# Two graph attention layers on 8192 nodes: the order of flags, copies, transposes and DMA issues changed at both ends of layer one

## The chip, the cores and the metric

The kernel runs on one core of a Trainium2 chip. The metric is the device time of one execution in microseconds. TensorE (PE in the profile) multiplies, VectorE (DVE) and ScalarE (ACT) compute elementwise, GpSimd (POOL) does small jobs, SyncE (SP) issues nearly all DMAs. Each engine works through its own list in order; a wait on a semaphore holds everything behind it on that engine.

## What is computed

```python
def layer0(x, adj, W, b_W, a_vec, b_a):          # N = 8192 nodes, D = 128
    h = x @ W.T + b_W
    e = (h @ a_vec[:D])[:, None] + (h @ a_vec[D:])[None, :] + b_a[0]
    e = where(e > 0, e, 0.2 * e)
    return softmax(where(adj > 0, e, -9e15), axis=1) @ h
def layer1(x, adj, W_fc, b_fc, w_att, b_att):
    H = x @ W_fc + b_fc
    s = (H @ w_att[:D])[:, None] + (H @ w_att[D:])[None, :] + b_att
    return softmax(where(adj > 0, s, -1e9), axis=1) @ H
x = layernorm(x + layer0(x, adj, ...), axis=-1)
x = layernorm(x + layer1(x, adj, ...), axis=-1)
```

`adj` is an int32 matrix of 8192 x 8192, 256 MB, and is read once.

## The kernel before

Rows are taken 128 at a time: 64 tiles. The exponential of a leaky relu takes one of two forms according to the sign of its argument, and each form is a product of a row factor and a column factor. So a tile of layer one is two sums over the 8192 columns, one over the edges with a positive argument (`wts_pos`) and one over the others (`wts_neg`). The weights are float16 in a high and a low half; the masks of edges are bits that TensorE reads as fp8. A tile is 64 steps of two matmuls (L1152).

**The way of a tile t to its masks.** SyncE loads the rows of adj in four quarters q (`feed(q, t)`, L311) into `adj_in`, which has one buffer a quarter; a feed waits until ScalarE has converted the same quarter of the tile before. ScalarE makes from each quarter a byte of presence (`make_present`, L466) and, for quarters 2 and 3, a sign of the argument (`make_signs`, L476). VectorE makes the same flag for quarters 0 and 1 (`make_branch`, L667) and joins flags and presence (`make_edges_low`, `make_edges_high`), then packs four columns into a byte (`make_codes`, L692). `edges` has one buffer, so the signs and the branch flags of tile t wait for the codes of tile t-1. SyncE turns the codes with a DMA transpose (`turn_words`, L321) and stores the result for layer two (`store_words`). VectorE unpacks the words into masks (`make_masks`, L798); two buffers.

**The way of a tile from its sums.** ScalarE copies and scales the sums (`copy_acc`, L501), VectorE folds them, adds the residual and takes mean and variance (`fold_tile`, L818), GpSimd makes the inverse deviation, VectorE normalises (`normalise`, L845). The new rows are turned on TensorE (`transpose_x1`, L1159), copied by ScalarE (`copy_x1T`, L510), multiplied with layer two's matrix (`make_h1`, L1163), finished on VectorE (`finish_h1`, L852) and stored by SyncE (`store_xh`, L336). The transpose and the product stand as jobs between steps of a later tile's multiply: `(8, job)` runs after the ninth step. The copy stands in ScalarE's list.

**The ends.** While the weights of layer one are made in eight groups of eight column tiles (loop over `n`, L881 on VectorE, L544 on ScalarE), flags of tiles 1 to 3 are made beside them (`flags_beside`), and TensorE does shares of tiles 0 and 1 (L1206 on). At the other end the weights of layer two are made in eight groups (`high_first`, L580, on ScalarE, `low1`, L951, on VectorE) beside tiles 62 and 63. In layer two a tile is 64 matmuls. Its words come back from DRAM; VectorE joins the two bits (`join_words1`) and unpacks them (`unpack1`). The first three tiles share groups (L1245), the others run one by one (`multiply1`, L1259).

The order of every list is written out by hand, in a function `iteration(n)` of each engine and a prologue.

Of the kernel before, what the change touches and what calls it, by code (L numbers as in the profile page):

```python
# [38 lines left out]
def build_two_layer_gat(nc, x, adj, w0, w0t, b0_col, b0, a12, ba, w1, b1, watt, packer, eye, out):  # L39
# [57 lines left out]
    with ctx:  # L97
# [195 lines left out]
        def _(sp):  # L293
# [63 lines left out]
            def iteration(n, u=0, fed=True, turned=True, stored=True):  # L357
                if stored:
                    store_words(n + 1, u)
                if n == 3:  # L360
                    store_xh(0)
                if n >= 2:
                    residual(n, u)
                if fed:
                    feed(0, n + 4, u)
                    feed(1, n + 4, u)
                if turned:
                    turn_words(n + 2, u)
                if fed:
                    feed(2, n + 4, u)  # L370
                    feed(3, n + 4, u)
# [73 lines left out]
        def _(act):  # L445
# [80 lines left out]
            def hi_halves(n):  # L526
# [16 lines left out]
                ((P_, 0, 3), (P_, 1, 3)), ((S_, 2, 3), (P_, 2, 3)))  # L543
            for n in range(NG):  # L544
# [7 lines left out]
                for make, q, tile in flags_beside[n]:  # L552
                    make(q, tile)
            make_signs(3, 3)
            make_present(3, 3)
            act.wait_ge(rows_out, 1)


            def iteration(n, u=0, last=False):
                copy_acc(n - 1, u)  # L560
                if n == 3:
                    copy_x1T(0)
                if n >= 4:
                    copy_x1T(n - 2, u)
                if not last:
                    make_present(0, n + 3, u)
                    if n == 3:
                        copy_x1T(1)
                    make_present(1, n + 3, u)
                    make_signs(2, n + 3, u)  # L570
# [32 lines left out]
            act.wait_ge(words_turned[1], 16 * JH)  # L603
            high_first(2)
            iteration(TILES - 2, last=True)
# [3 lines left out]
            high_first(5)  # L609
            copy_x1T(TILES - 2)  # L610
            high_first(6)
# [28 lines left out]
        def _(dve):  # L640
# [240 lines left out]
            for n in range(NG):  # L881
# [8 lines left out]
                if n in (1, 3, 6):  # L890
                    if n > 1:
                        make_edges_high(n // 3)
                        make_codes(n // 3)
                    make_branch(1 + n // 3)
                if n in (2, 4, 7):
                    make_edges_low((2, 4, 7).index(n) + 1)
# [72 lines left out]
            def iteration(n, u=0, masked=True, coded=True, branched=True, beside=(), after=()):  # L969
# [7 lines left out]
                if coded:  # L977
# [3 lines left out]
                          16 * (u + (n - 1) // 2 + 1), stats_made)  # L981
                for job in after:
# [62 lines left out]
            def iteration1(t, b, nth, nth_w, last=False, older=True):  # L1045
                if not last and (not isinstance(t, int) or t > 1):
                    join_words1(t + 1, 1 - b, nth_w)
                    unpack1(t + 1, 1 - b, older=not isinstance(t, int) or t > 2)
                fold_tile(fold1, t - 1, 1 - b, k1[:, 0:1], acc1_copied, x1_landed[1 - b], 16 * nth, stats1)
                normalise(t - 1, 1 - b, rstd1, out_made, out_stored[1 - b], 16 * (nth - 1) if older else None)  # L1050

            for b in range(2):
                dve.wait_ge(xh_stored[b], 16 * JH)
            iteration1(1, 1, 1, 32, older=False)
            iteration1(2, 0, 1, 32, older=False)
# [38 lines left out]
        def _(pe):  # L1094
# [78 lines left out]
            def iteration(n, u=0):  # L1173
                t, b = 2 * u + n, n % 2
                jobs = []
                if n == 3:
# [124 lines left out]
```

## Time and profile before

| what | us |
|---|---|
| runs | 1506.62, 1506.41, 1502.74; median 1506.41 |
| the profiled execution | 1503.16, its span 1501.4 |
| busy in the span: TensorE / VectorE / ScalarE / GpSimd | 1443.8 / 1223.4 / 924.8 / 257.3 |
| mean granted clock of TensorE | 0.983 of full speed |
| ScalarE, start to start: a conversion or a sign pass of a quarter / a copy of sums / a copy of turned rows / eight products and a high half | 1.9 / 0.7 / 0.2 / 3.4 |
| VectorE, start to start: branch flags / low edges / upper edges and codes / fold / masks of a tile / finish of a block | 2.3 / 1.2 / 3.2 / 2.7 / 2.7 / 0.55 |

Durations in the lower two lines are from one start to the next on that engine's timeline, which is a little less than the length shown for one instruction, since an instruction starts before the one ahead of it has ended. The rows further down are as the profile prints them: a start, a length, engine, line, operation, `out<-in` and, in square brackets, the idle time ahead of it with what ended it. PEclk is the granted clock of TensorE: 1.00 is full speed, 0.50 half.

### The profile page before, as it was taken

The page shows a single profiled execution, that of the slowest core. Times are in us where ns is not written, and L with a number is a line of the kernel's source. Part 1 is how long each engine was busy: PE and PEld are TensorE (multiplying, and loading weights), DVE is VectorE, ACT ScalarE, POOL GpSimd, SP SyncE. Part 2 cuts the span into 40 slices and gives each one's busy share as a digit, 9 for nine tenths or more (in the row PEclk, how much of TensorE's full clock was granted, in tenths as well). Part 3 has the DMA queues.
Part 4 walks back from the last instruction along what each step waited for, and adds up shares of the span by engine and source line. Part 5 has one row for each costly group of instructions (what it writes and reads, how often), then busy time and mean ns, then how long its engine had stood idle before and what let it go on. Part 6 is the DMA issues. An engine that isn't in the chain of part 4 may idle for free.

```text
span 1501.4 us, 36363 instructions
## 1 busy us (share of the span) xinstructions
PE 1443.8 (96%) x12874; PEld 1269.5 (85%) x12874; DVE 1223.4 (81%) x2796; ACT 924.8 (62%) x853; POOL 257.3 (17%) x327
## 2 busy tenths in 40 slices
PE   8677999999999999999999999999899999999998
PEld 7556888888888888888888888887788888888887
DVE  5988889888888888888988888976777777777775
ACT  6998889888888888888988888852000010001000
POOL 0002212212212122221221212211101000100010
PEclk9888999999999999999999999999999999999999
DMA  8469999999999999999999999951121121111110
GB/s 294 171 235 335 312 348 347 333 345 342 339 344 336 345 329 353 336 346 330 350 335 342 322 363 323 309 150 47 56 59 54 54 59 53 54 54 59 53 53 24
DMA packets 173626, 348.85 MB, mean 232 GB/s; under 512 B 78752, under 2 KB 124448, under 8 KB 140832
## 3 DMA queue, kind: packets, MB, share of 16 engines
q1 hardware_dynamic: 172592, 348.24, 71.2%
q10 hardware_dynamic: 1008, 0.26, 0.1%
q8 instruction: 16, 0.26, 0.1%
q14 instruction: 10, 0.08, 0.0%
HBM read 302.32 MB, written 29.36 MB: 221 GB/s over the span
## 4 chain that ended last, share of the span: by engine, by line
PE 89%; DVE 5%; ACT 3%; DMA 1%; issue 1%; POOL 0%; ACTq 0%; SPq 0%; DVEq 0%; POOLq 0%
PE psum L1152 56%; PE psum L1239 30%; ACT present L473 1%; PE psum L1167 1%; PE psum L1120 1%; ACT edges L481 1%; DVE masks L787 1%; DMA words<-codes 1%; PE psum L1161 0%; DMA b_sb<-in_b_col 0%; DMA adj_in<-xh_dram 0%; PE psum L1108 0%; DVE edges L697 0%; DVE scratch L264 0%; DVE edges L688 0%
## 5 line engine op out<-in xcount | busy, mean ns | idle before, releaser
L1152 PE MATMUL psum<-wts_neg,masks 128*128 128x258 f16 x3968 | 883.1, 274 | 0.0
L1152 PE MATMUL psum<-wts_pos,masks 128*128 128x258 f16 x3968 | 883.0, 273 | 0.0
L473 ACT ACTIVATE present<-adj_in,sig_bias 128x2048 fp8e3<-128x2048 int32 x256 | 503.9, 1991 | 0.0
L1152 PEld LDWEIGHTS psum<-wts_pos,masks 128*128 128x128 fp8e4 x3968 | 387.4, 98 | 50.2
L1152 PEld LDWEIGHTS psum<-wts_neg,masks 128*128 128x128 fp8e4 x3968 | 386.2, 97 | 51.1
L1239 PE MATMUL psum<-s_row,masks 128*128 128x258 f16 x3584 | 413.9, 274 | 6.0 <-DVE masks L787 6.0
L1239 PEld LDWEIGHTS psum<-s_row,masks 128*128 128x128 fp8e4 x3584 | 350.5, 98 | 59.0 <-issue 6.2
L1068 POOL TENSOR_TENSOR veps<-mv,eps 128x1 f32<-128x1 f32 x128 | 152.2, 1189 | 1157.0 <-DVE mv L843 1157.0
L787 DVE TENSOR_SCALAR masks<-words 128x1024 uint16<-128x1024 uint16 x768 | 269.2, 420 | 86.6 <-DMA words<-codes 36.7
L481 ACT ACTIVATE edges<-s_row,neg_thr 128x2048 int8<-128x2048 f32 x128 | 255.1, 1994 | 50.0 <-DVE codes L702 50.0
L630 ACT ACTIVATE acc<-psum,scale_first 128x258 f32<-128x258 f32 x64 | 30.5, 477 | 408.1 <-PE psum L1239 408.1
L671 DVE TENSOR_SCALAR edges<-s_row,thr 128x4096 uint8<-128x4096 f32 x63 | 148.1, 2351 | 0.1
L849 DVE TENSOR_SCALAR scratch<-scratch,mv,rstd 128x128 f32<-128x128 f32 x128 | 53.3, 417 | 72.3 <-POOL rstd L1070 70.2
L697 DVE SCALAR_TENSOR_TENSOR edges<-edges 128x1024 uint32<-128x1024 uint32 x64 | 78.5, 1226 | 6.6
L960 DVE SCALAR_TENSOR_TENSOR words<-present 128x1024 uint16<-128x1024 uint16 x64 | 78.1, 1220 | 1.3
L688 DVE SCALAR_TENSOR_TENSOR edges<-edges,present 128x1024 uint32<-128x1024 uint32 x64 | 77.9, 1217 | 0.6 <-ACT present L473 0.6
L680 DVE TENSOR_TENSOR edges<-present,edges 128x1024 uint32<-128x1024 uint32 x64 | 77.6, 1213 | 0.0
L1070 POOL TENSOR_TENSOR rstd<-veps,minus_half 128x1 f32<-128x1 f32 x128 | 72.0, 562 | 10.0
L1239 PE MATMUL psum<-wts_neg,masks 128*128 128x258 f16 x512 | 67.3, 273 | 0.0
L829 DVE TENSOR_TENSOR scratch<-acc 128x258 f32<-128x258 f32 x128 | 53.8, 421 | 15.4 <-ACT acc L631 10.6
L1202 PE MATMUL psum<-wts_neg,masks 128*128 128x258 f16 x128 | 35.2, 312 | 22.6 <-DVE masks L787 11.4
L1239 PEld LDWEIGHTS psum<-wts_neg,masks 128*128 128x128 fp8e4 x512 | 49.9, 98 | 7.3
(146 smaller groups left out, 883.7 us busy)
## 6 DMA issues: line engine op xcount, KB each, us to landing
adj_in<-in_adj SPq DMA_DIRECT2D x256, 1024.0 KB, 6.6
words_dram<-words SPq DMA_DIRECT2D x64, 256.0 KB, 5.7
present<-words_dram SPq DMA_DIRECT2D x64, 256.0 KB, 2.6
xh_dram<-scratch SPq DMA_DIRECT2D x64, 128.0 KB, 5.9
masks<-in_x SPq DMA_DIRECT2D x16, 256.0 KB, 4.6
x_res<-in_x SPq DMA_DIRECT2D x64, 64.0 KB, 5.3
x_res<-xh_dram SPq DMA_DIRECT2D x64, 64.0 KB, 1.7
out<-scratch SPq DMA_DIRECT2D x64, 64.0 KB, 1.6
```

What stands on the lines that cost most here:

```text
L473: nc.scalar.activation(present[:, q, :].bitcast(FLAG), adj_in[:, q, :], ACT.Sigmoid, bias=sig_bias[:, 0:1], scale=64.0, saturate=False).th ...
L481: nc.scalar.activation(edges[:, q, :].bitcast(I8), s2_row[:, q * CH:(q + 1) * CH], ACT.Sign, bias=neg_thr[:, ds(t, 1)]).then_inc(signs_mad ...
L671: nc.vector.tensor_scalar(edges[:, 0:2, :].rearrange("p q c -> p (q c)"), s2_row[:, 0:2 * CH], thr[:, ds(t, 1)], NEG_BYTE, ALU.is_gt, ALU. ...
L680: nc.vector.tensor_tensor(to, present[:, 0:2, :].rearrange("p q c -> p (q c)").bitcast(U32), to, ALU.bitwise_and).then_inc(edges_low, 1)
L688: nc.vector.scalar_tensor_tensor(to, to, POS_BITS, present[:, 2:4, :].rearrange("p q c -> p (q c)").bitcast(U32), ALU.bitwise_xor, ALU.bit ...
L697: nc.vector.scalar_tensor_tensor(of[:, 0], of[:, 1], 2, of[:, 0], ALU.logical_shift_left, ALU.bitwise_or).then_inc(pairs_made, 1)
L787: return nc.vector.tensor_scalar(dst[:, QK * q:QK * (q + 1)].rearrange("p k i -> p (k i)").bitcast(U16), src.rearrange("p k i -> p (k i)") ...
L960: nc.vector.scalar_tensor_tensor(flat, words_in[:, b, :], 1, words_in[:, b, :], ALU.logical_shift_right, ALU.bitwise_or).then_inc(any_made, 1)
L1068: nc.gpsimd.tensor_tensor(veps[:, :], mv[:, b, 1:2], eps[:, :], ALU.add).then_inc(veps_s, 1)
L1070: nc.gpsimd.tensor_tensor(rstd[:, b:b + 1], veps[:, :], minus_half[:, :], ALU.pow).then_inc(done, 1)
L1152: last = nc.tensor.matmul(acc_ps[b][kind][:, 0:COLS], stationary(masks[:, b, kind], j), wts[:, j, :], start=(n == 0), stop=(n == TILES - 1))
L1239: done = nc.tensor.matmul(to[:, 0:COLS], stationary(mask, j), wts[:, j, :], start=(j == GJ * first), stop=(j == GJ * last + GJ - 1))
```

## The change

Nothing is computed otherwise; instructions change places.

- VectorE: branch flags and low edges of tile 3 leave the loop over weight groups (n = 6 and 7) and go into iteration 1, behind the masks of tile 2; upper edges and codes of tile 3 go behind the fold of tile 0.
- ScalarE: of tile 3, the sign pass and the conversion of quarter 2 leave the last weight group. Behind the weights now stand: sign pass 2, the copy of tile 0's sums, conversion 2, sign pass and conversion 3. The copy of tile 1's sums goes behind two conversions of tile 4. The copies of turned rows of blocks 0, 1, 2 go to other places in iterations 2, 3, 4.
- TensorE: the transpose of block 0 goes from tile 3 to the end of tile 2, that of block 1 and both products of blocks 1 and 2 later in tiles 3 and 4. At the start of layer two the last transpose, product and maximum each go one group later.
- SyncE: the codes of tiles 3 and 4 are turned ahead of the first two feeds of the iteration; the first store of a row block goes behind them.
- End of layer one: ScalarE's copies of iteration 62 go ahead of `high_first(2)`, `high_first(6)` ahead of a copy. VectorE's join and unpack of tile 3 of layer two go ahead of the folds of tiles 0 and 1.

```diff
             def iteration(n, u=0, fed=True, turned=True, stored=True):       # SyncE
                 if stored:
                     store_words(n + 1, u)
-                if n == 3:
-                    store_xh(0)
                 if n >= 2:
                     residual(n, u)
+                if n <= 2:
+                    turn_words(n + 2, u)
                 if fed:
                     feed(0, n + 4, u)
                     feed(1, n + 4, u)
-                if turned:
+                if turned and n > 2:
                     turn_words(n + 2, u)
+                if n == 3:
+                    store_xh(0)
                 if fed:
                     feed(2, n + 4, u)
                     feed(3, n + 4, u)
...
-                ((P_, 0, 3), (P_, 1, 3)), ((S_, 2, 3), (P_, 2, 3)))
+                ((P_, 0, 3), (P_, 1, 3)), ())
...
+            act.wait_ge(rows_out, 1)
+            make_signs(2, 3)
+            copy_acc(0)
+            make_present(2, 3)
             make_signs(3, 3)
             make_present(3, 3)
-            act.wait_ge(rows_out, 1)
             def iteration(n, u=0, last=False):
-                copy_acc(n - 1, u)
-                if n == 3:
-                    copy_x1T(0)
-                if n >= 4:
+                if n >= 3:
+                    copy_acc(n - 1, u)
+                if n >= 5:
                     copy_x1T(n - 2, u)
                 if not last:
                     make_present(0, n + 3, u)
+                    make_present(1, n + 3, u)
+                    if n == 1:
+                        copy_acc(1)
+                    if n in (2, 4):
+                        copy_x1T(n - 2)
+                    make_signs(2, n + 3, u)
                     if n == 3:
                         copy_x1T(1)
-                    make_present(1, n + 3, u)
-                    make_signs(2, n + 3, u)
                     make_present(2, n + 3, u)
...
+            iteration(TILES - 2, last=True)
             high_first(2)
-            iteration(TILES - 2, last=True)
             high_first(3)
             high_first(4)
             iteration(TILES - 1, last=True)
             high_first(5)
+            high_first(6)
             copy_x1T(TILES - 2)
-            high_first(6)
...
-                if n in (1, 3, 6):
-                    if n > 1:
-                        make_edges_high(n // 3)
-                        make_codes(n // 3)
+                if n in (3, 6):
+                    make_edges_high(n // 3)
+                    make_codes(n // 3)
+                if n in (1, 3):
                     make_branch(1 + n // 3)
-                if n in (2, 4, 7):
-                    make_edges_low((2, 4, 7).index(n) + 1)
+                if n in (2, 4):
+                    make_edges_low(n // 2)
...
+                if n == 1:
+                    make_branch(3)
+                    make_edges_low(3)
-                if coded:
+                if coded and n > 1:
                     make_edges_high(n + 2, u)
                     make_codes(n + 2, u)
                 fold_tile(fold, t - 1, 1 - n % 2, cst[:, 5:6], acc_copied, x_res_landed[(n - 1) % 2],
                           16 * (u + (n - 1) // 2 + 1), stats_made)
+                if n == 1:
+                    make_edges_high(3)
+                    make_codes(3)
...
-                if not last and (not isinstance(t, int) or t > 1):
+                if not last and (not isinstance(t, int) or t > 2):
                     join_words1(t + 1, 1 - b, nth_w)
-                    unpack1(t + 1, 1 - b, older=not isinstance(t, int) or t > 2)
+                    unpack1(t + 1, 1 - b, older=True)
...
+            join_words1(3, 1, 32)
+            unpack1(3, 1)
             for b in range(2):
                 dve.wait_ge(xh_stored[b], 16 * JH)
-            iteration1(1, 1, 1, 32, older=False)
-            iteration1(2, 0, 1, 32, older=False)
+            iteration1(1, 1, 1, None, older=False)
+            iteration1(2, 0, 1, None, older=False)
...
+                if n == 2:
+                    jobs.append((52, lambda: transpose_x1(0, 0)))
                 if n == 3:
-                    jobs += [(2, lambda: transpose_x1(0, 0)), (8, lambda: make_h1(0, older=False)),
-                             (16, lambda: transpose_x1(1, 1)), (30, lambda: make_h1(1))]
+                    jobs += [(8, lambda: make_h1(0, older=False)), (36, lambda: transpose_x1(1, 1)),
+                             (56, lambda: make_h1(1))]
                 if n >= 4:
-                    jobs += [(6, lambda: transpose_x1(t - 2, b)), (24, lambda: make_h1(t - 2))]
+                    at = (24, 44) if n == 4 else (6, 24)
+                    jobs += [(at[0], lambda: transpose_x1(t - 2, b)), (at[1], lambda: make_h1(t - 2))]
...
-            between = {(0, 6): lambda: transpose_x1(TILES - 1, 1), (1, 1): lambda: make_h1(TILES - 1),
-                       (1, 3): lambda: turn_top(2), (2, 3): add_mean}
+            between = {(1, 0): lambda: transpose_x1(TILES - 1, 1), (1, 2): lambda: make_h1(TILES - 1),
+                       (1, 4): lambda: turn_top(2), (2, 3): add_mean}
```

In the diff the parts follow one another as in the file: SyncE, ScalarE (from `flags_beside`), VectorE (from `if n in (1, 3, 6)`), TensorE (from `jobs.append`).

## Rows read from the trace of the kernel before

**Rows 1.** Windows: busy of PE, PEld, DVE, ACT, POOL, then PEclk, DMA share, GB/s.
```profile
140.20:146.00 5.80, 5.80 (x27) 4.25 (x28) 5.63 (x13) 3.16 (x3) 1.37 (x1) 0.50 0.93 283
200.00:950.00 750.00, 750.00 (x6813) 664.58 (x6811) 655.16 (x1353) 654.95 (x467) 170.80 (x156) 1.00 1.03 341
1001.30:1030.00 28.70, 28.69 (x259) 25.40 (x260) 22.23 (x62) 15.77 (x42) 7.00 (x7) 1.00 0.31 96
```
**Rows 2.** Timeline of PE, 79 to 141 us.
```profile
79.33 0.37 PE L1202 MATMUL psum<-wts_neg,masks 128*128 128x258 f16 x1 [5.14 <-DVE wts_neg L280]
...
101.27 0.27 PE L1202 MATMUL psum<-wts_neg,masks 128*128 128x258 f16 x1 [0.99 <-DVE wts_neg L280]
...
114.13 0.27 PE L1152 MATMUL psum<-wts_neg,masks 128*128 128x258 f16 x1
...
140.14 0.80 PE L1167 MATMUL psum<-w_sb,rep 128*128 128x128 f32 x2 [9.66 <-ACT rep L512]
```
**Rows 3.** Waits of PE over the span: total us, times, longest.
```profile
PE psum L1167 <- ACT rep L512: 12.5, 2, 9.7
...
PE psum L1161 <- DVE scratch L849: 1.5, 1, 1.5
```
**Rows 4.** Timeline of PE, 997 to 1075 us.
```profile
1001.31 0.49 PE L1167 MATMUL psum<-w_sb,rep 128*128 128x128 f32 x2 [2.85 <-ACT rep L512]
...
1054.94 1.45 PE L1239 MATMUL psum<-s_row,masks 128*128 128x258 f16 x6 [5.98 <-DVE masks L787]
...
1064.95 6.42 PE L1239 MATMUL psum<-s_row,masks 128*128 128x258 f16 x56
```
**Rows 5.** Timeline of DVE, 96 to 146 us.
```profile
96.34 2.35 DVE L671 TENSOR_SCALAR edges<-s_row,thr 128x4096 uint8<-128x4096 f32 x1
...
101.03 1.22 DVE L680 TENSOR_TENSOR edges<-present,edges 128x1024 uint32<-128x1024 uint32 x1
...
110.27 0.76 DVE L787 TENSOR_SCALAR masks<-words 128x1024 uint16<-128x1024 uint16 x2 [2.82 <-PE psum L1202]
...
124.84 2.77 DVE L787 TENSOR_SCALAR masks<-words 128x1024 uint16<-128x1024 uint16 x8 [3.41 <-DMA words<-codes]
...
128.11 1.23 DVE L688 SCALAR_TENSOR_TENSOR edges<-edges,present 128x1024 uint32<-128x1024 uint32 x1
...
145.86 0.42 DVE L829 TENSOR_TENSOR scratch<-acc 128x258 f32<-128x258 f32 x1
```
**Rows 6.** Timeline of ACT, 101 to 111 us.
```profile
101.24 1.06 ACT L274 ACTIVATE wts_pos<-scratch 128x1024 f16<-128x1024 f32 x1 [0.30 <-DVE wts_neg L280]
...
103.15 1.99 ACT L481 ACTIVATE edges<-s_row,neg_thr 128x2048 int8<-128x2048 f32 x1
...
110.72 0.46 ACT L506 ACTIVATE acc<-psum,alpha 128x258 f32<-128x258 f32 x1
```
**Rows 7.** Landing of the turns at 96.42 and 115.86; the page's row of feeds.
```profile
DMA to landing us min/median/max: 3.5/3.5/3.5
...
DMA to landing us min/median/max: 9.0/9.0/9.0
...
adj_in<-in_adj SPq DMA_DIRECT2D x256, 1024.0 KB, 6.6
```
**Rows 8.** Timeline of ACT, 996 to 1001 us.
```profile
996.85 2.43 ACT L591 ACTIVATE present<-adj_in,vK 128x128 f32<-128x128 f32 x8
...
1000.28 0.46 ACT L506 ACTIVATE acc<-psum,alpha 128x258 f32<-128x258 f32 x1
```
**Rows 9.** Timeline of DVE, 1048 to 1053 us.
```profile
1048.08 0.43 DVE L829 TENSOR_TENSOR scratch<-acc 128x258 f32<-128x258 f32 x1 [4.99 <-ACT acc L631]
...
1052.11 1.22 DVE L960 SCALAR_TENSOR_TENSOR words<-present 128x1024 uint16<-128x1024 uint16 x1
```
**Rows 10.** Waits of DVE between 150 and 950 us.
```profile
DVE masks L787 <- DMA words<-codes: 32.0, 20, 2.9
DVE masks L787 <- PE psum L1152: 24.6, 28, 2.9
```

## The prediction

> **What bounds the kernel.** I read the waits of TensorE first, then its busy time by stage, then the timelines of each engine around the longest waits. (Durations without a group are those of the table under the profile, from one start to the next.) Between 200 and 950 us TensorE is busy 750 of 750 us at full clock [rows 1]. One tile of layer one is 128 matmuls, 0.11 us apart [rows 2], one transpose and one feature product, 14.4 us; nothing off TensorE can shorten that. What a reordering can win is the time in which TensorE waits, and the time after a long wait in which its clock is at the lower of its two levels, 1.2 and not 2.4 GHz. Four waits touch the edited lines: 12.5 us in two pieces for the copy of the transposed rows (9.66 in tile 3, 2.85 in tile 62), 6.0 for masks in layer two, 1.5 for the last normalised rows [rows 2, 3, 4]; besides, 0.99 for weights at 101.27 [rows 2].
> The clock: after waits of 9.66 and 5.14 us the matmuls restart at the 1.2 GHz level (0.42 us each; 0.50 granted in the 5.8 us from 140.2 [rows 1, 2]), and so after 5.98 us (6 matmuls in 1.45 us [rows 4]). After 2.85 us (1001.31) the granted clock of the next 28.7 us is 1.00 [rows 1, 4]. Those 5.8 us hold 27 matmuls where full speed holds 53: a loss of 2.9 us.
>
> **The end of the weights.** VectorE loses two instructions before the last weights: the flag row of tile 3 (96.34, 2.3 us) and its low edges (101.03, 1.2 us) [rows 5]. The low halves of group 6 then end at 98.8 and not 101.1, so the share that began at 101.27 after 0.99 us idle follows at once. The last group gains only 0.3: ScalarE idled 0.30 us for VectorE at 101.24 and is otherwise full [rows 6]. It need not gain more: TensorE still has 64 matmuls, 7.0 us, before it needs that group. Tile 2 starts 1.15 us earlier, at 112.98 for 114.13 [rows 2].
>
> **What that costs on ScalarE.** Before, signs and conversions of tile 3's upper quarters ran from 103.15 to 110.72, four in 7.57 us, 1.9 each, and the copy of tile 0's sums followed [rows 6]. Now that copy stands after the first of them and must wait for tile 0's last share. VectorE's last quarter of masks waits for the same event, at 110.27 before [rows 5], so 109.1 now. ScalarE, done with one sign at 104.8, sits idle 4.3 us with three instructions queued behind it. From 109.2: copy 0.7, three flags 5.7, end 115.7 (was 110.7); two conversions of tile 4, copy of tile 1, four flags: 3.8 + 0.7 + 7.6, end 127.8. VectorE meanwhile does masks of tile 2 (to 109.8), flag row 2.3, low edges 1.2, the fold of tile 0 2.7, edges and codes of tile 3 3.2: codes at 119.3, against 114.2 before. Five microseconds late.
>
> **The turned words.** SyncE now issues the turn of tile 3's codes before feeds 0 and 1 of tile 5. Before, issued at 115.86 behind two feeds, it took 9.0 us and VectorE began the masks at 124.84 after a wait; a turn with little ahead of it took 3.5 [rows 5, 7]. I take 3.5 to 4.5: words at about 123.3, masks done at 126. Tile 3 is due on TensorE at 112.98 + 14.1 + 0.1 = 127.2, so the 5 us late are hidden with 1 us to spare; by 9.0 us tile 3 would wait 3.8. The two feeds leave at 120.7 and 121.8 rather than 113.5 and 115.4; ScalarE wants their data at 127.8 and 129.7. With the median of 6.6 us for a feed [rows 7] they land at 127.3 and 128.4, 0.5 and 1.3 us in time. Tile 4's turn leaves at 131.1 ahead of tile 6's feeds; its masks are not wanted before 139. The first row-block store moves behind two feeds and tile 5's turn: it lands near 153 instead of 145, which holds VectorE's third normalise about 1.5 us; tile 5's masks have 9 us of room there.
>
> **The row blocks.** The transpose of block 0 goes to the end of tile 2, its product stays after 9 of 64 steps (two matmuls, 0.22 us) of tile 3, due at 127.2 + 2.0 = 129.2. Its copy stands on ScalarE behind two conversions of tile 5, which begin at 127.8: ready at 131.8. So the 9.66 us wait shrinks to about 2.7. From 131.9 TensorE needs 10.9 us to the product of block 1 (after step 57), due at 142.8. Its copy is now queued behind the sign pass of tile 6, and that waits for the codes of tile 5. VectorE's chain to them is the same list as before, from tile 4's upper edges at 128.11 to the fold at 145.86, 17.75 us [rows 5]; it starts when tile 4's last conversion is done, 127.8, and ends at 145.6. Sign pass 1.9, copy 0.3: TensorE resumes at 148.0 after 5.2 us. That is nearest to the 5.14 and 5.98 us waits, so I take the lower clock and 2.9 us. Tile 3 then ends at 148.0 + 0.2 + 7 steps of 0.22 + 2.9 = 152.7. Before: 140.14 + 0.2 + 55 steps of 0.22 + transpose and product 0.3 + 2.9 = 155.7. **Ramp: 3.1 us won.** Bounds: if the clock stays up after 5.2 us, 6.0; if the chain on ScalarE or a feed slips by 3 us, nothing. A lower clock after the first, 2.7 us wait would cost nothing, since it only fills the second.
>
> **Tiles 61 to 63.** The copies of the second-last iteration go ahead of a group of weights of layer two that took ScalarE from 996.85 to 1000.28 [rows 8]. They are then done at 997.9; TensorE reaches the product at 998.3. The wait of 2.85 is gone, 3.0 us start to start. The group ends 0.9 us later and its low half is not due before 1004. ScalarE is now busy until 1008.2, 0.8 past the (earlier) end of tile 62; the chain of the last block has 1.5 us of room for it. **3.0 us**; bounds 2.2 to 3.0. The group moved ahead of the copy of block 62 is done 1.6 us before that copy's transpose.
>
> **The start of layer two.** The last transpose moves behind one more group, 8 matmuls, 0.88 us: of the 1.5 us wait 0.6 stays. **0.9 us**. Product and maximum keep their distance, the last weights keep 4 us of room.
> Tile 3's join and masks move before the fold of tile 0, into 5 us in which VectorE was idle, and so the 5.98 us wait and the lower clock behind it go. What is late next: tile 4's masks. They stand behind two folds with their normalise, 4.03 us each (1048.08 to 1052.11 [rows 9]): start 1056.14, TensorE starts as far behind them as it did behind tile 3's, 2.83 us (1052.11 to 1054.94 [rows 4, 9]), at 1058.97. Tile 3 has ended by 1056.1, so 2.85 us of wait take its place. Before, tile 4 began at 1064.95 [rows 4]. **6.0 us.** Bounds: 3.1 if the clock falls in that wait, 8.8 if it did not exist. The nearest row, 2.85 us at 1001.31, kept the clock. Afterwards VectorE needs 6.9 us a tile and TensorE 7.15, no more waits.
>
> **Sum.** 3.1 + 3.0 + 0.9 + 6.0 = 13.0 us. The profiled execution took 1503.16 (span 1501.4), so 1490.2. The runs shown have median 1506.41, lowest 1502.74: with the profiled one they are two and two, mean 1504.7. I take the change from there: 1491.7.
>
> **Rivals.** (1) *The wait before tile 4 of layer two drops the clock.* For it: it is idle as long as the one at 1001.31, but one row is thin evidence. Price 2.9, time 1494.6. The Trainium skill (TensorE: Matmul & The Clock Gate, What's actually happening) says that the point at which the clock changes differs from run to run; by it a wait of this size could fall either way, and the sum would lie between 1491.7 and 1494.6. No run here shows a repeat. Chance 0.15.
> (2) *The ramp gives nothing*: the copy of block 1 takes the whole place of that of block 0, because a late feed or ScalarE's idle 4.3 us slip tile 5's codes 3 us more: 1494.8. Chance 0.14.
> (3) *The ramp gives more*: the clock survives the 5.2 us wait, or that wait is shorter: 1488.8. Chance 0.15.
> (4) *Slower.* Tile by tile the loop codes, turn, masks, codes is the bound: 2.7 + 3.2 us of VectorE and a turn. At 9.4 us it is 15.3 against 14.4. Before, the 12.6 us lost in tile 3 gave masks a lead of nearly a tile; now about 10 us, gone after 12 tiles, then 0.9 a tile over 46: 41 us, time 1533. It decides from a mean loop of about 14.9 on. Against it: between 150 and 950 us the masks waited 28 times for TensorE itself and 20 for the turn [rows 10], so the loop ran at the pace of TensorE with time left. Chance 0.05.
> (5) *The edits around layer two don't act* (a landing or a semaphore I have not seen holds tile 3's masks and the copies anyway): only the ramp, 1501.6, no measurable change. Chance 0.08.
> The forecast has 0.43. All cases but 4 and 5 are faster by over 0.3% (4.5 us, about what a measurement of this kernel can tell from no change): 0.87; same 0.08; slower 0.05. Range: from 1486 (case 3, counted from the lower runs) to 1499 (cases 1 and 2 together, from the upper); outside stay cases 4 and 5.
>
> **What the profile after would show.** Tile 2 starting near 113.0. ScalarE idle about 4 us near 105, released by TensorE. VectorE's wait for tile 3's words nearly gone, tile 3 on TensorE without a wait near 127. Two waits for the transposed rows, near 129 (2 to 3 us) and 143 (about 5), the second followed by half the clock. No wait in tile 62. In layer two a wait of about 0.6 at the last transpose, none before tile 3, one of 2.8 before tile 4 with the clock at 1.00. It would be wrong if masks of tiles 3 to 8 hold TensorE, if the second wait in tile 3 is much longer than 5 us, or if the wait before tile 4 is followed by the lower clock.

## The result and the profile after

Measured: 1492.79 us median of 6 runs (1490.26 to 1495.03). The kernel before, on the same chip: 1503.18 us median of 6 runs. Ratio 0.9925, 95% interval 0.9910 to 0.9941. That is 10.4 us faster, with the ratio's interval 8.9 to 13.5; forecast were 13.0 us and 1491.7 us. The time lies 1.1 us from the forecast because two misses offset each other: the change gave 2.6 us less than the sum, and the time before, which I had set to 1504.7, is 1503.2 by these runs and by all later ones.

The profiled execution took 1491.71 us (span 1489.9, mean granted clock 0.990; before 1503.16, 1501.4 and 0.983). From L360 on lines have other numbers now: the copy of the transposed rows is L514 (was L512), masks L795 (L787), normalise L857 (L849), the transpose L1177 (L1161), the product L1183 (L1167), layer two's matmuls L1258 (L1239).

The waits of TensorE over the span (us in total, times, longest), which answer to [rows 3], and the same waits in its timeline, which answer to [rows 2, 4]:

```profile
PE psum L1183 <- ACT rep L514: 6.5, 3, 3.4
...
PE psum L1258 <- DVE masks L795: 2.9, 1, 2.9
...
PE psum L1177 <- DVE scratch L857: 2.3, 2, 1.7
```

```profile
133.28 0.49 PE L1183 MATMUL psum<-w_sb,rep 128*128 128x128 f32 x2 [2.47 <-ACT rep L514]
...
149.55 0.49 PE L1183 MATMUL psum<-w_sb,rep 128*128 128x128 f32 x2 [3.44 <-ACT rep L514]
...
170.07 0.33 PE L1177 MATMUL psum<-eye_sb,scratch 128*128 128x128 f32 x1 [1.66 <-DVE scratch L857]
...
996.62 0.38 PE L1183 MATMUL psum<-w_sb,rep 128*128 128x128 f32 x2
...
1027.28 0.30 PE L1177 MATMUL psum<-eye_sb,scratch 128*128 128x128 f32 x1 [0.67 <-DVE scratch L857]
...
1053.52 6.42 PE L1258 MATMUL psum<-s_row,masks 128*128 128x258 f16 x56 [2.89 <-DVE masks L795]
```

There are the two waits in tile 3 (2.47 and 3.44 us for the one of 9.66), none in tile 62 (996.62, before 1001.31 behind 2.85 us), 0.67 for 1.5 at the last transpose, and 2.89 us ahead of tile 4 of layer two, which starts at 1053.52 for 1064.95. Not forecast is the wait at 170.07: a transpose that stands for normalised rows. (The third wait of L1183 is 0.56 us, at 162.19.)

The granted clock is the last column but two; these windows answer to [rows 1]:

```profile
133.30:134.30 1.00, 1.00 (x9) 0.92 (x10) 0.86 (x5) 1.00 (x1) 0.00 (x0) 1.00 0.97 393
134.30:137.70 3.40, 3.40 (x19) 2.40 (x17) 3.14 (x5) 3.40 (x3) 2.19 (x1) 0.51 1.24 299
137.70:146.10 8.40, 8.40 (x76) 7.19 (x74) 7.45 (x20) 7.36 (x6) 1.93 (x3) 1.00 0.97 401
149.50:170.00 20.50, 18.29 (x161) 15.68 (x161) 15.80 (x34) 16.48 (x12) 6.35 (x6) 1.00 1.07 340
1053.50:1062.00 8.50, 8.48 (x76) 7.42 (x77) 6.65 (x22) 0.74 (x2) 0.74 (x2) 1.00 0.21 70
```

The clock went to its lower level (1.2 GHz, 0.51) once, about 1 us after the shorter first wait had ended, and stayed up after the longer second one. In the 3.40 us at that level 16 matmuls started (the 19 of the row count those that reach over an edge of the window) where 31 would have: 15 times 0.11, so 1.7 us lost.

VectorE, to be read against [rows 5], and ScalarE, against [rows 6]:

```profile
120.13 0.69 DVE L710 SCALAR_TENSOR_TENSOR codes<-edges 128x512 uint32<-128x512 uint32 x1
...
125.23 2.77 DVE L795 TENSOR_SCALAR masks<-words 128x1024 uint16<-128x1024 uint16 x8 [0.64 <-DMA words<-codes]
...
147.13 0.42 DVE L837 TENSOR_TENSOR scratch<-acc 128x258 f32<-128x258 f32 x1
...
156.50 0.35 DVE L857 TENSOR_SCALAR scratch<-scratch,mv,rstd 128x128 f32<-128x128 f32 x1 [3.76 <-DMA xh_dram<-scratch]
...
169.54 0.47 DVE L857 TENSOR_SCALAR scratch<-scratch,mv,rstd 128x128 f32<-128x128 f32 x1 [0.18 <-POOL rstd L1086]
```

```profile
110.70 0.48 ACT L508 ACTIVATE acc<-psum,alpha 128x258 f32<-128x258 f32 x1 [4.78 <-PEq L1233]
...
144.57 2.00 ACT L475 ACTIVATE present<-adj_in,sig_bias 128x2048 fp8e3<-128x2048 int32 x1 [0.33 <-DMA adj_in<-in_adj]
...
149.26 0.24 ACT L514 COPY rep<-psum 128x128 f32<-128x128 f32 x1
```

ScalarE's idle time for tile 0's last share is there (4.78 us for 4.3). The last instruction of tile 3's codes starts at 120.13, so they are ready at 120.8, forecast 119.3; 1.0 us of that is the later first share (below). Tile 3's words cost VectorE 0.64 us where it had waited 3.41, and tile 3 starts on TensorE without a wait. The third normalise, at 156.50, stood 3.76 us for the row-block store that the change moved (landed at 156.4, forecast near 153). The chain that ended last goes through that store (start, us, what):

```profile
147.74 3.12 SPq L328
150.91 5.49 DMA xh_dram<-scratch
...
169.54 0.48 DVE scratch L857
170.07 0.33 PE psum L1177
```

One note for comparing traces: the first share of tile 0 started between 66.3 and 69.9 us in the 14 profiles of this study (66.55 before, 67.59 after), ahead of every edit. Below, "from the first share" takes that off. So counted, the transpose in tile 61, near the end of the steady loop, shows what the ramp gained: it stands 913.1 us from the first share before (979.69) and 910.4 after (978.01).

### The profile page after: what moved, and what is told of

The parts are those of the page before. It is cut to its first block, busy times and chain, and to the rows that moved or that the text cites. A ratio compares the mean times of both kernels' runs of the same rounds, so it can differ in the third digit from the quotient of the medians.

```text
span 1489.9 us, 36362 instructions
## 1 busy us (share of the span) xinstructions
PE 1439.9 (97%) x12874; PEld 1267.4 (85%) x12874; DVE 1223.3 (82%) x2796; ACT 923.3 (62%) x853; POOL 256.7 (17%) x327
## 4 chain that ended last, share of the span: by engine, by line
PE 89%; DVE 6%; ACT 1%; issue 1%; DMA 1%; POOL 1%; SPq 0%; ACTq 0%; DVEq 0%; POOLq 0%
PE psum L1168 56%; PE psum L1258 30%; PE psum L1221 1%; PE psum L1183 1%; DVE masks L795 1%; PE psum L1136 1%; ACT present L475 1%; PE psum L1177 0%; DVE scratch L264 0%; DVE edges L679 0%; DMA b_sb<-in_b_col 0%; DVE wts_pos L280 0%; DVE edges L705 0%; POOL veps L1084 0%; PE psum L1124 0%
## 5 line engine op out<-in xcount | busy, mean ns | idle before, releaser
L1258 PE MATMUL psum<-s_row,masks 128*128 128x258 f16 x3584 | 411.1, 273 | 2.9 <-DVE masks L795 2.9
L1258 PEld LDWEIGHTS psum<-s_row,masks 128*128 128x128 fp8e4 x3584 | 349.0, 97 | 54.8 <-issue 3.4
L795 DVE TENSOR_SCALAR masks<-words 128x1024 uint16<-128x1024 uint16 x768 | 269.1, 420 | 74.3 <-DMA words<-codes 34.4
L857 DVE TENSOR_SCALAR scratch<-scratch,mv,rstd 128x128 f32<-128x128 f32 x128 | 53.3, 417 | 74.8 <-POOL rstd L1086 69.0
L1258 PE MATMUL psum<-wts_neg,masks 128*128 128x258 f16 x512 | 67.3, 273 | 0.0
L1258 PEld LDWEIGHTS psum<-wts_neg,masks 128*128 128x128 fp8e4 x512 | 49.9, 98 | 7.3
```

The lines of the kernel that those rows point to most:

```text
L795: return nc.vector.tensor_scalar(dst[:, QK * q:QK * (q + 1)].rearrange("p k i -> p (k i)").bitcast(U16), src.rearrange("p k i -> p (k i)") ...
L1258: done = nc.tensor.matmul(to[:, 0:COLS], stationary(mask, j), wts[:, j, :], start=(j == GJ * first), stop=(j == GJ * last + GJ - 1))
```

## The experiments

All times are medians, with the ratio to the kernel before on the same chip (1503.15 to 1503.22 us there) and its interval; each kernel has one profile. In the cuts of code, `...` stands for lines left out.

**The two halves of the change.** One kernel is the kernel before with only the edits of tiles 61 to 63 and of layer two, below; the other is the changed kernel without them.

```
+            iteration(TILES - 2, last=True)
             high_first(2)
-            iteration(TILES - 2, last=True)
...
+            high_first(6)
             copy_x1T(TILES - 2)
-            high_first(6)
...
+            join_words1(3, 1, 32)
+            unpack1(3, 1)
...
-            between = {(0, 6): lambda: transpose_x1(TILES - 1, 1), (1, 1): lambda: make_h1(TILES - 1),
-                       (1, 3): lambda: turn_top(2), (2, 3): add_mean}
+            between = {(1, 0): lambda: transpose_x1(TILES - 1, 1), (1, 2): lambda: make_h1(TILES - 1),
+                       (1, 4): lambda: turn_top(2), (2, 3): add_mean}
```

> The kernel before with only the edits at the end of layer one and the start of layer two (copies of iteration 62 ahead of a weight group, high_first(6) ahead of a copy, last transpose, product and maximum one group later, join and masks of tile 3 ahead of the folds). Theory 'independent parts': in the two traces these places differ by 3.1 + 0.9 + 5.8 = 9.8 us, so about 1493.4 against 1503.2; the wait of 9.7 us in tile 3 stays, the one in tile 62 is gone, a wait of 2.9 stands before tile 4 of layer two with the clock at 1.00. Rival 'the wait before tile 4 sometimes drops the clock': the same trace or one with half clock after that wait, and then about 1496. Rival 'coupled': the tail's gain needs the ramp's, under 7 us.

> The changed kernel with the edits around layer two undone: only the ramp is changed. Theory: the last block's rows of the traces put the ramp at 1.7 us, 2.7 if the later start of the first share (67.6 for 66.6, ahead of every edit) is chance: 1500.5 to 1501.5 against 1503.2. Rival 'the ramp gives nothing': 1503. Rival 'the ramp was good for 6 us and the tail for less': 1497.

Measured: the end edits alone 1494.15 us (ratio 0.9944, 0.9927 to 0.9961), 9.0 us faster; the ramp edits alone 1501.19 us (0.9990, 0.9980 to 1.0001), 2.0 us, not told apart from nothing. Together 11.0, beside 10.4 measured for the whole. So nearly all of the change is its end. One part of the split is chance, though. In the profile of the end edits alone, the stretch from the transpose in tile 61 (978.70) to the end of the span is 8.1 us shorter than before; another 1.4 us were won ahead of it, in a ramp that was not edited, because behind the 9.71 us wait of tile 3 the lower clock lasted 3.04 us after the restart and not 6.02 (and the first share came 0.4 us later). In the first kernel the wait ahead of tile 4 of layer two is there, and the lower clock behind it (timeline of TensorE, and windows of TensorE alone with its clock):

```profile
1054.22 8.06 PE L1241 MATMUL psum<-s_row,masks 128*128 128x258 f16 x56 [2.90 <-DVE masks L787]
```

```profile
1054.20:1055.10 0.90, 0.88 (x8) 0.95 0.49 184
1055.10:1058.60 3.50, 3.50 (x19) 0.53 0.09 23
1058.60:1062.00 3.40, 3.40 (x32) 1.00 0.37 96
```

A wait of the same length kept the clock in the changed kernel's profile and lost it here.

**The join alone.** The kernel before with one edit, the 6.0 us term of the sum.

```
+            join_words1(3, 1, 32)
+            unpack1(3, 1)
...
-            iteration1(1, 1, 1, 32, older=False)
+            iteration1(1, 1, 1, None, older=False)
...
```

> The kernel before with one edit alone: join and masks of tile 3 of layer two made ahead of the fold of tile 0. By the prediction 6.0 us (5.98 of wait and 2.9 of lower clock, less 2.85 of a new wait before tile 4): 1497.2; 3.1 to 4.3 if the lower clock follows the new wait, 1499 to 1500. Rival: the wait before tile 3 stays, because another landing holds it: 1503.2.

Measured: 1499.11 us (0.9977, 0.9968 to 0.9987), 4.1 us faster. Its trace, three rows of TensorE's timeline and one window with its clock:

```profile
1001.27 0.49 PE L1169 MATMUL psum<-w_sb,rep 128*128 128x128 f32 x2 [2.92 <-ACT rep L512]
...
1035.57 0.38 PE L1169 MATMUL psum<-w_sb,rep 128*128 128x128 f32 x2
...
1060.82 6.42 PE L1241 MATMUL psum<-s_row,masks 128*128 128x258 f16 x56 [2.94 <-DVE masks L787]
```

```profile
1002.27:1003.27 1.00, 1.00 (x7) 0.50 1.01 328
```

From the last product to tile 4 it is 25.25 us, where it was 31.01 before (1033.94 to 1064.95): 5.8 us, as forecast, with the clock kept. What is missing to 5.8 stands in tile 62: there the clock fell behind a 2.92 us wait (0.50 in the last row), where it had stayed up behind 2.85 us before, and from that wait to the last product it is 34.30 us for 32.63. So this profile, 1499.01 us and next to the median, is the 5.8 us less 1.7 of lower clock in a place that the edit doesn't touch. How the other nine executions divide it isn't shown.

**The turn behind the feeds.** The changed kernel with the turns of tiles 3 and 4 in their former place.

```
-                if n <= 2:
-                    turn_words(n + 2, u)
...
-                if turned and n > 2:
+                if turned:
```

> The changed kernel with the turns of the codes of tiles 3 and 4 back behind feeds 0 and 1. Theory A (as the prediction priced it): the turn of tile 3 takes about 9 us instead of 3.5, its masks come 4 to 5 us later, and TensorE waits up to 3 us at tile 3's first matmul; this wait is taken from the 2.5 us wait for the product of block 0, so that the total rises by 1 to 2 us, 1493 to 1495, or by nothing if ScalarE's copy chain moves too. Theory B (late turns are hidden, feeds ahead cure the 0.5 us for which conversions waited for feeds): the total is unchanged or 0.5 us lower, 1492.3.

Measured: 1495.83 us (0.9948, 0.9931 to 0.9965), 3.0 us slower than the changed kernel by medians, with intervals that just overlap. The way is theory A's, the size more than its 1 to 2 us. The transpose in tile 61 is 914.0 us from the first share, for 910.4 in the changed kernel and 913.1 before: in this trace nothing of the ramp's gain is left. VectorE and TensorE in its timelines:

```profile
131.44 2.77 DVE L793 TENSOR_SCALAR masks<-words 128x1024 uint16<-128x1024 uint16 x8 [5.81 <-DMA words<-codes]
```

```profile
134.37 0.37 PE L1166 MATMUL psum<-wts_neg,masks 128*128 128x258 f16 x1 [4.50 <-DVE masks L793]
...
154.88 0.80 PE L1181 MATMUL psum<-w_sb,rep 128*128 128x128 f32 x2 [5.38 <-ACT rep L512]
```

The other ramp edits need the turn ahead: without it tile 3 waits 4.50 us for masks, and every later step is late with it.

**The moved store, and the moved copy.** In one kernel the store of the first row block goes back ahead of the residual, feeds and turn. In the other the copy of tile 0's sums goes behind all flags of tile 3, so that ScalarE doesn't stand with three instructions queued.

```
+                if n == 3:
+                    store_xh(0)
                 if n >= 2:
                     residual(n, u)
...
-                if n == 3:
-                    store_xh(0)
```

```
-            copy_acc(0)
             make_present(2, 3)
             make_signs(3, 3)
             make_present(3, 3)
+            copy_acc(0)
```

> The changed kernel with one move undone: the first store of a row block stands ahead of residual, feeds and turn of SyncE's iteration 3 again. Theory 'the store held the chain': in the changed kernel VectorE's third normalise waits 3.8 us for that store to land, and TensorE then 0.6 and 1.7 us for blocks 2 and 3. All three waits go: 2.2 us, about 1490.6 against 1492.8. Rival 'the upstream pace holds it': VectorE's wait moves to another cause (words or POOL), TensorE's two waits stay, no change. Rival 'feeds late': the feeds of tile 7 go later by the wait for the finished block and the masks of tile 7 are late: slower.

> The changed kernel with the copy of tile 0's sums behind all flags of tile 3 on ScalarE, so that ScalarE no longer idles 4.8 us at 105.9. Theory 'VectorE is the bound there': the codes of tile 3 stay at 120.8, since they stand behind branch flags, low edges and fold on VectorE; the sign pass of tile 4 waits for them, so ScalarE idles later instead; the first copy of turned rows comes 0.8 us earlier, the first wait in tile 3 is 1.7 instead of 2.5 us, total gain at most 1 us: 1492. Rival 'ScalarE's idle time is on the path': everything behind it comes 4.8 us earlier, the first wait in tile 3 goes and the second shrinks to nothing: 1487 to 1489.

Measured: store first 1491.47 us (0.9927, 0.9911 to 0.9944); copy behind 1492.08 us (0.9927, 0.9911 to 0.9944): neither is told apart from the changed kernel by time. In the trace of the first the normalise is at 152.49 without a DMA wait, but VectorE then stands for the turned words of tile 5 instead, and the transpose of block 3 waits 1.12 us:

```profile
156.06 2.77 DVE L795 TENSOR_SCALAR masks<-words 128x1024 uint16<-128x1024 uint16 x8 [1.96 <-DMA words<-codes]
```

```profile
168.24 0.33 PE L1177 MATMUL psum<-eye_sb,scratch 128*128 128x128 f32 x1 [1.12 <-DVE scratch L857]
```

From the first share that transpose is at 100.9 us, for 102.5 in the changed kernel: 1.6 us of 3.76 came through. The 0.56 us wait at 162.19 is gone too: it stood for a copy on ScalarE behind two conversions, and those had waited 2.19 us at 158.10, until VectorE, late by its own wait, had used the bytes before them. In the second kernel ScalarE's 4.78 us idle are gone and reappear in two pieces (2.18 us at 113.23, 1.31 us for VectorE's codes at 119.17); the first wait of tile 3 is 2.04 for 2.47 and the second 3.87 for 3.44. ScalarE's idle time cost nothing: VectorE was the later one.

**Is the copy of block 1 the bound?** Store first, and that copy two conversions earlier on ScalarE.

```
+                    if n == 3:
+                        copy_x1T(1)
                     make_present(0, n + 3, u)
                     make_present(1, n + 3, u)
...
                     make_signs(2, n + 3, u)
-                    if n == 3:
-                        copy_x1T(1)
```

> The changed kernel with the first row-block store back ahead of the feeds and the copy of block 1's transposed rows taken two conversions of tile 6 earlier on ScalarE. Theory A (the third normalise sets when TensorE can go on, because the transpose of block 3 needs it): the second wait of tile 3, 3.43 us, shrinks by up to 3 us, and the wait before the transpose of block 3, 1.1 us with the store back in its place, grows by as much, to about 4; total unchanged, near 1491.5. Theory B (the copies alone set it): the second wait shrinks by 3 us and nothing grows; near 1488.5.

Measured: 1495.60 us (0.9942, 0.9921 to 0.9964), not faster, and by medians 2.8 us slower than the changed kernel and 4.1 slower than store first; the intervals overlap. TensorE's timeline:

```profile
159.54 0.49 PE L1183 MATMUL psum<-w_sb,rep 128*128 128x128 f32 x2 [1.57 <-ACT rep L514]
...
169.95 0.48 PE L1177 MATMUL psum<-eye_sb,scratch 128*128 128x128 f32 x1 [4.20 <-DVE scratch L857]
```

Theory A holds for what sets the pace: the 3.43 us wait went, and 1.57 and 4.20 us came in its place. The total was not unchanged, as it had said. Behind the 4.20 us wait the clock was low (2.6 us lost in this profile), and the transpose of block 3 itself is 1.7 us later from the first share (102.6 for 100.9), because the turned words of tile 5 took 10.4 us to land and not 8.9 and VectorE stood 3.45 us for them and not 1.96. Why this turn took longer is open. What sets the end of the ramp is VectorE's fourth normalise (that of block 3, which the expectation miscounts as the third), not ScalarE's copies.

**Filling the waits.** The same, with TensorE's row-block jobs moved to later steps of the tiles.

```
-                    jobs += [(8, lambda: make_h1(0, older=False)), (36, lambda: transpose_x1(1, 1)),
-                             (56, lambda: make_h1(1))]
+                    jobs += [(28, lambda: make_h1(0, older=False)), (52, lambda: transpose_x1(1, 1)),
+                             (62, lambda: make_h1(1))]
...
-                    at = (24, 44) if n == 4 else (6, 24)
+                    at = (24, 44) if n < 11 else (6, 24)
...
```

> As the kernel with the early copy of block 1, but on TensorE the product of block 0 stands after 28 steps of tile 3, the transpose of block 1 after 52, the product of block 1 after 62, and in tiles 4 to 10 transposes stand after 24 and products after 44 steps. Theory A (TensorE waits because its row-block jobs stand ahead of VectorE's and ScalarE's work, and the matmuls of the tile can fill that time): the 2.5 us wait goes and with it the half clock behind it (1.7 us), the later ones shrink to under 1 us in all, and VectorE's feed-bound chain does not matter: 4 to 6 us less than the changed kernel, 1486 to 1488. Theory B (masks or VectorE's chain are the bound just behind): new waits at the first matmul of tiles 4 to 6 take it back; near 1491.

Measured: 1491.64 us (0.9919, 0.9900 to 0.9937), 1.2 us from the changed kernel, which the intervals don't tell apart, and not the 4 to 6 of theory A. The 2.47 us wait is gone, and the clock is 1.00 from 130 to 142 us, so there the lower clock did come from that wait. Theory B is nearer, though the waits came at transposes and not at first matmuls. Waits of TensorE and of VectorE in its trace (120 to 1000 and 150 to 260 us):

```profile
PE psum L1177 <- DVE scratch L857: 7.3, 3, 3.2
```

```profile
DVE masks L795 <- DMA words<-codes: 9.6, 5, 4.1
```

The last of the three is at 256.40 (3.17 us), in tile 11, the first whose transpose stands early again: TensorE gave time back there.

**The wait ahead of tile 4 of layer two.** The changed kernel; VectorE makes the masks of tile t+2, not t+1, ahead of the fold of tile t-1.

```
-                if not last and (not isinstance(t, int) or t > 2):
-                    join_words1(t + 1, 1 - b, nth_w)
-                    unpack1(t + 1, 1 - b, older=True)
+                if nth_w is not None:
+                    join_words1(t + 2, b, nth_w)
+                    unpack1(t + 2, b, older=True)
...
```

> The changed kernel, with VectorE in layer two making tile t+2's masks, not tile t+1's, ahead of the fold of tile t-1. Theory A (tile 4's masks stand behind two folds, and that alone makes the 2.9 us wait before tile 4): the wait is gone, nothing takes its place: 2.9 us less, 1489.9; where the half clock had followed the wait, 1.7 us more. Theory B (VectorE is the bound from there on, and an order moves the wait only): a wait of about 2.9 us turns up before tile 5 or 6; 1492.8.

Measured: 1489.17 us (0.9906, 0.9889 to 0.9922), 3.6 us faster than the changed kernel by medians, with intervals that overlap a little. In the traces it is 3.05 us less from the last product to the end of the span: the 2.9, and theory A. That the rest of the 3.6 is the 1.7 us of lower clock, which the changed kernel may pay in some executions, fits but isn't shown. No wait of layer two's matmuls is left in the list. This profile also shows what a lower clock behind the second wait in tile 3 does:

```profile
150.30:155.80 5.50, 5.50 (x25) 3.99 (x26) 3.01 (x6) 5.50 (x3) 3.18 (x3) 0.50 1.07 303
155.80:170.00 14.20, 14.20 (x131) 12.56 (x129) 12.11 (x25) 10.12 (x9) 2.43 (x2) 1.00 1.09 356
```

The half clock from 150.31 on cost 2.8 us of matmuls, and the waits of 0.56 and 1.66 us are gone (14.20 of 14.20 us busy). From the first share the transpose in tile 61 is at 910.8 for 910.4: the lost clock cost 0.4 us, since TensorE would have waited for VectorE's held normalise there.

**Both repairs, and two more attempts at the ramp.** First masks and store together; then with the turns of tiles 5 and 6 ahead of the feeds as well; then with the late jobs and the early copy of block 1 besides.

```
-                if n <= 2:
+                if n <= 4:
                     turn_words(n + 2, u)
```

> The two edits that removed a wait each, together: masks of tile 4 of layer two ahead of a fold, and the first row-block store back ahead of the feeds. If waits simply add up: 1489.2 less the 0.6 to 2.2 us that the store was seen to cost, 1487 to 1488.6. If the store's wait is only the turned words' wait under another name (VectorE then stood 1.96 us for the words of tile 5), 1489.2.

> As the run before, with the turns of the codes of tiles 5 and 6 also ahead of feeds 0 and 1. Theory A (in the ramp the loop codes, turn, masks, codes is the bound, 16 to 17 us a tile from the masks of tile 3 to those of tile 5, and each turn behind feeds lengthens it): masks of tile 5 start 1 to 3 us earlier, the third normalise follows, and the wait at the transpose of block 3 goes: 1 to 2 us less than the run before. Theory B (feeds held back behind a turn make ScalarE late by as much): no change, or 1 to 2 us more.

> The run before with the late row-block jobs of tiles 3 to 10 and the early copy of block 1. There the time in tile 3 was full, but waits of 3.2, 0.9 and 3.2 us turned up at transposes of tiles 5, 9 and 12, when VectorE had stood 9.6 us for turned words. Theory A (the loop round the turn is the bound): with the turns ahead the waits for words fall and 2 to 4 us are kept: 1483 to 1486. Theory B (TensorE needs its lag behind VectorE in the steady loop, whose pace is that of TensorE with hardly a margin, so whatever the ramp saves is given back at the first transpose that stands early again): no gain over the run before, 1487 to 1489.

Measured: 1486.56 us (0.9890, 0.9874 to 0.9907), 1486.42 (0.9888, 0.9872 to 0.9905) and 1486.67 (0.9888, 0.9872 to 0.9905). The first is 16.6 us faster than the kernel before, where the change gave 10.4. The store is worth 2.6 us here, a little over the upper end of what was expected, by medians of which the intervals overlap. The other two add nothing: theory B in both. With the turns ahead the masks of tile 5 are 2 us earlier (from the first share 86.3 for 88.4), but no wait at the transpose of block 3 was left to be shortened: in both profiles the clock fell behind the second wait of tile 3 as well, and its 1.7 us lie where that wait had been. With late jobs the waits are again at transposes, one of them (1.79 us, 255.48) where the early place begins.

## Why the prediction held, and where it did not

*End of the weights.* Forecast 1.15 us, and in the trace about 0.7 once the later start of the first share is taken off. ScalarE's idle time, the late codes (119.3 forecast, 120.8 measured), the turn that is quick when it goes first and the hidden masks of tile 3 came as worked out. The turn's bound (9 us behind feeds: tile 3 waits 3.8) was measured as 4.50 us, and the end time was 3.0 us longer.

*The two waits of tile 3.* Forecast 2.7 and 5.2 us, TensorE back at 148.0 (149.0 with the later first share). Measured 2.47, then 1.7 of lower clock, then 3.44, back at 149.55. The sum 7.6 for 7.9 holds, and so does "a lower clock after the first wait would cost nothing": it took its 1.7 us from the second wait.

*The clock.* This step failed. I took it that a wait of 5.2 us drops the clock at a price of 2.9 us and one of 2.7 or 2.85 does not. All 14 profiles together, waits of tile 3 onwards:

| length of the wait (how many) | behind or in how many the clock fell | cost in matmuls |
|---|---|---|
| 0.4 to 1.8 us (26) | 0 | |
| 2.0 to 3.2 us (22) | 17 | 1.55 to 1.7 us |
| 3.4 to 3.9 us (7) | 4 | 1.7 us, once 2.8 |
| 4.2 to 9.7 us (8) | 8 | 1.5 to 3.0 us |

Behind the same wait of 2.9 us ahead of tile 4 it fell 5 times in 8, behind the one in tile 62 once in 3, and behind all 8 first waits of tile 3 (2.04 to 2.48 us). So rival 1 was no outsider with 0.15. Its price is 1.7 us and not 2.9, as the clock falls there between 0.15 us ahead of the restart and 0.9 us behind it, and not far inside the wait. That the changed kernel's own profile kept the clock there, as forecast, was luck. The Trainium skill (TensorE: Matmul & The Clock Gate, What's actually happening) says that the point at which the clock changes differs from run to run; it says so of the first matmuls of a kernel. These traces show the same of a fall behind a wait, with 5 of 8 for one and the same wait.

*The moved store.* This step failed too, in size and in who pays. Forecast: the third normalise held 1.5 us, harmless, as tile 5's masks have 9 us of room. Measured: held 3.76 us, because the store went out at 150.91, took 5.49 us and stood behind a turn. The room was counted for the masks, but the first that needs VectorE's list is TensorE's transpose of the next block, seven steps into tile 5 (1.66 us of wait), and a copy on ScalarE (0.56). Putting the store back took 1.6 us off in the trace; 1.12 us of wait stayed, for turned words.

*The ramp* (3.1 us) came to 2.0 by medians, with an interval from -0.2 to 3.0. The 2.9 us that I charged for a clock behind the second wait were not paid in the changed kernel's profile, and 2.2 us of waits that the sum lacks came instead; where the clock does fall it hides them. The same 2.9 us stand in the sum for the kernel before, behind its 9.66 us wait. Its profile paid 3.0, but the two kernels with its ramp unedited (end edits alone, join alone) paid 1.5 and 1.9, and have the transpose in tile 61 at 911.7 and 912.0 us from the first share. The changed kernel's 910.4 is 2.7 us better than the one profile and 1.3 and 1.6 better than the others. So the term was near by luck: its two charges for the clock were mis-sized and the store's waits were missing.

*Tile 62, the last transpose, layer two* (3.0, 0.9, 6.0): in the profiles 3.1, the wait 1.48 to 0.67, 5.8. Alone they gave 9.0 for 9.9 by medians. The lower clock ahead of tile 4, 1.7 us in 5 profiles of 8, makes 1.1 us on average, which is of that size; no run shows that it is that. What the join alone lacked (4.1 for 6.0) was in its profile the lower clock behind the wait in tile 62, which this kernel keeps.

*Rivals 2 to 5.* Rival 2 is not far off (2.0 us and not resolved from none), though by another way than a late feed: feeds of tile 6 cost ScalarE 0.71 and 0.33 us. Rival 4, the loop round the turn, did not slow the kernel (TensorE is busy 750.00 of 750 us from 200 to 950), but in the ramp VectorE does stand for turned words (9.6 us in five waits with the late jobs), and part of what TensorE gained there stood again at the first early transpose (3.17 and 1.79 us). Rival 5 is out.

What stays open: why the clock fell behind all 8 first waits of tile 3 and in tile 62 once in 3, at nearly the same length. No run varied the work before a wait alone. The intervals of most pairs of these kernels overlap, so steps of 1 to 3 us between them rest on one trace each.

## What to carry to other kernels

When a wait is shortened, follow each moved store to the instruction that must wait for it, and that instruction's engine to its next consumer of any kind, not only to the one whose room was counted. Where the engines of a steady loop run at nearly the same pace, look for time saved in the ramp at the first job that stands early again: here 3.17 us of it turned up there as a wait. The waits at the end, 9.8 us between the two traces, came through, less 1.7 us where the clock fell. In this kernel a wait of 2 to 4 us is priced as its length plus a share of the clock's fall, and one profile of the kernel before is one throw of that too.

## What the runs showed of the hardware

A turn of 256 KB of codes landed 4.3 us after its issue when it went ahead of the feeds (120.93 in the changed kernel) and 8.9 us after it right behind two feeds (122.57 with the turn behind); the next turn there, 3.6 us after the feeds, took 5.1. The store of 128 KB took 5.49 us with the DMA engines busy all the time (share 1.05 between 145 and 160 us). TensorE's clock fell about 1 us after a restart from a wait of only 2.04 us, and stayed up after one of 3.44 us. All 17 times that it fell after the restart the cost was 1.7 us; where it had fallen far inside a longer wait it was anything from 1.5 to 3.0 us. A fall was nearly free where TensorE would have waited next anyway (2.8 us of matmuls cost 0.4 us of time).
